# Experts' gate and up computed transposed, from weights that ScalarE copies to a fixed place per tile

## The diff under test

Gate and up are computed with the weights as the stationary operand and x turned as the moving one, in three blocks of at most 128 inner columns each, so that they come out turned and down reads VectorE's product directly. `turn_h`, `h_out` and the buffer `h` go away. ScalarE loads the expert's number too and copies the tile's 704 columns of gate and up weights to `wt`, a place without a register in its address, two tiles ahead. Silu and product run over 384 columns instead of 352. The banks of PSUM that come free make the turned x and the result of down double. Not shown: the names of the signals, and a memset of the part of `h` behind column 352, which falls with it.

```diff
-        xT, sg, h, hT = sb("xT", [P, 2, P]), sb("sg", [P, 2, I]), sb("h", [P, 2, IP]), sb("hT", [P, 2, 3, P])
+        xT, sg, hT = sb("xT", [P, 2, P]), sb("sg", [P, 2, IP]), sb("hT", [P, 2, IP])
+        wt = sb("wt", [P, 2, 2 * I])
...
-        XB, YB = 6, 7
+        XB, YB = 4, 6
...
                 def turn_x(n):
                     b, k = at(n)
                     pe.wait_ge(xs_in[0 if k < G[1] else 1], 16 * (b + 1))
-                    wait(pe, xt_out, n)
-                    pe.transpose(ps[:, XB, 0:P], xs[:, b, k, :], ident).then_inc(xt_ready, 1)
+                    wait(pe, xt_out, n - 1)
+                    pe.transpose(ps[:, XB + n % 2, 0:P], xs[:, b, k, :], ident).then_inc(xt_ready, 1)
 
                 def gate_up(n):
                     wait(pe, xt_out, n + 1)
                     wait(pe, silu_ready, n - 1)
                     wait(pe, h_ready, n - 1)
-                    e = bass.ds(expert[n], 1)
-                    pe.matmul(ps[:, n % 2, 0:I], xT[:, n % 2, :], WE[:, e, 0:I].rearrange("p o i -> p (o i)"), start=True, stop=True)
-                    pe.matmul(ps[:, 2 + n % 2, 0:I], xT[:, n % 2, :], WE[:, e, I:2 * I].rearrange("p o i -> p (o i)"),
-                              start=True, stop=True).then_inc(gu_ready, 1)
-
-                def turn_h(n):
+                    wait(pe, wt_ready, n + 1)
+                    for k in range(2):
+                        for m in range(3):
+                            r = min(P, I - P * m)
+                            ins = pe.matmul(ps[0:r, 2 * k + n % 2, P * m:P * (m + 1)],
+                                            wt[:, n % 2, I * k + P * m:I * k + P * m + r], xT[:, n % 2, :],
+                                            start=True, stop=True)
+                    ins.then_inc(gu_ready, 1)
+
+                def down(n):
                     wait(pe, h_ready, n + 1)
-                    wait(pe, ht_out, n - 1)
-                    for m in range(3):
-                        ins = pe.transpose(ps[:, 4 + n % 2, P * m:P * (m + 1)], h[:, n % 2, P * m:P * (m + 1)], ident)
-                    ins.then_inc(ht_ready, 1)
-
-                def down(n):
-                    wait(pe, ht_out, n + 1)
-                    wait(pe, y_out, n)
+                    wait(pe, y_out, n - 1)
...
-                        ins = pe.matmul(ps[:, YB, 0:P], hT[0:r, n % 2, m, :],
+                        ins = pe.matmul(ps[:, YB + n % 2, 0:P], hT[0:r, n % 2, P * m:P * (m + 1)],
...
                         gate_up(n + 1)
-                    turn_h(n)
                     if n:
                         down(n - 1)
...
-                    act.activation(sg[:, n % 2, :], ps[:, n % 2, 0:I], ACT.Silu).then_inc(silu_ready, 1)
-
-                def h_out(n):
-                    act.wait_ge(ht_ready, n + 1)
-                    wait(act, y_psum, n - 1)
-                    act.activation(hT[:, n % 2, :, :].rearrange("p m k -> p (m k)"), ps[:, 4 + n % 2, 0:IP], ACT.Copy).then_inc(ht_out, 1)
-
+                    act.activation(sg[:, n % 2, :], ps[:, n % 2, 0:IP], ACT.Silu).then_inc(silu_ready, 1)
+
+                def weights_of(n):
+                    b, k = at(n)
+                    if k == 0:
+                        act.wait_ge(ranked, NR * b + OWNERS)
+                    e = bass.ds(act.value_load(OWN[0:1, b, k:k + 1], min_val=0, max_val=E - 1), 1)
+                    wait(act, gu_ready, n - 1)
+                    act.activation(wt[:, n % 2, :], WE[:, e, 0:2 * I].rearrange("p o i -> p (o i)"), ACT.Copy).then_inc(wt_ready, 1)
+
+                weights_of(0)
+                weights_of(1)
                 x_out(0)
                 x_out(1)
                 silu(0)
                 for n in range(N):
                     if n + 2 < N:
                         x_out(n + 2)
+                        weights_of(n + 2)
                     if n + 1 < N:
                         silu(n + 1)
-                    h_out(n)
...
-                    wait(dve, ht_ready, n - 1)
-                    dve.tensor_tensor(h[:, n % 2, 0:I], sg[:, n % 2, :], ps[:, 2 + n % 2, 0:I], ALU.mult).then_inc(h_ready, 1)
+                    wait(dve, y_psum, n - 1)
+                    dve.tensor_tensor(hT[:, n % 2, :], sg[:, n % 2, :], ps[:, 2 + n % 2, 0:IP], ALU.mult).then_inc(h_ready, 1)
```

More of the change, by code:

```diff
@@ L1019, in experts @@
         scattered, xs_in = ([sem("ex_%s%d" % (n, b)) for b in range(2)] for n in ("scattered", "xs_in"))
-        xt_ready, xt_out, gu_ready, silu_ready, h_ready, ht_ready, ht_out, y_psum, y_out = (
-            sem("ex_" + n) for n in "xt_ready xt_out gu_ready silu_ready h_ready ht_ready ht_out y_psum y_out".split())
+        xt_ready, xt_out, gu_ready, silu_ready, h_ready, y_psum, y_out, wt_ready = (
+            sem("ex_" + n) for n in "xt_ready xt_out gu_ready silu_ready h_ready y_psum y_out wt_ready".split())
         ONE_HOT, TOTALS, OFFSETS, ROUNDED, BEGINS, ENDS, PAST, OWNERS, PLACES, NR = 1, 2, 3, 4, 5, 6, 7, 8, 9, 9
@@ L1054, in rank @@
                     small = 2 * P + 64 * b
-                    pe.wait_ge(made, 6)
+                    pe.wait_ge(made, 5)
                     pe.wait_ge(ranked, r + ONE_HOT)
@@ L1169, in x_out @@
                     wait(act, gu_ready, n - 1)
-                    act.activation(xT[:, n % 2, :], ps[:, XB, 0:P], ACT.Copy).then_inc(xt_out, 1)
+                    act.activation(xT[:, n % 2, :], ps[:, XB + n % 2, 0:P], ACT.Copy).then_inc(xt_out, 1)
                 def silu(n):
@@ L1202, in _ @@
                 pool.memset(full[:, :], 1.0).then_inc(made, 1)
-                pool.memset(h[:, :, I:IP], 0.0).then_inc(made, 1)
                 pool.iota(tile_no[:, :], [[1, NT]], base=0, channel_multiplier=0, allow_small_or_imprecise_dtypes=True).then_inc(made, 1)
-                pool.wait_ge(made, 3)
+                pool.wait_ge(made, 2)
                 pool.affine_select(below[:, :], full[:, :], [[1, P]], ALU.is_gt, 0.0, base=0, channel_multiplier=-1).then_inc(made, 1)
@@ L1287, in _ @@
                 then(dve.tensor_reduce(same[:, :], ident.rearrange("p (c e) -> p e c", e=E), AX.X, ALU.add))
-                dve.wait_ge(made, 6)
+                dve.wait_ge(made, 5)
                 then(dve.tensor_tensor(same_below[:, :, :], below[:, :].rearrange("p (c e) -> p c e", e=E),
@@ L1311, in result @@
                     dve.wait_ge(y_psum, n + 1)
-                    dve.tensor_copy(ys[:, b, k, :], ps[:, YB, 0:P]).then_inc(y_out, 1)
+                    dve.tensor_copy(ys[:, b, k, :], ps[:, YB + n % 2, 0:P]).then_inc(y_out, 1)
                 hidden(0)
```

## The computation

```python
logits = xf @ router_w.T
top_vals, top_idx = jax.lax.top_k(logits, TOP_K)          # TOP_K = 2
top_w = jax.nn.softmax(top_vals, axis=-1)
combine = jnp.einsum('tke,tk->te', jax.nn.one_hot(top_idx, E), top_w)
g = jnp.einsum('th,eih->eti', xf, Wg)                     # H = 128, I = 352, E = 8
u = jnp.einsum('th,eih->eti', xf, Wu)
h = jax.nn.silu(g) * u
y = jnp.einsum('eti,ehi->eth', h, Wd)
out = jnp.einsum('te,eth->th', combine, y)
```

## The kernel as it stood

| | before |
|---|---|
| median of 3 runs | 913.45 us (911.78 to 918.84) |
| the profiled execution: time, span | 909.56 us, 907.4 us |
| mean granted clock of TensorE | 0.914 |
| busy over the span: PE, PEld | 759.3 us (84%), 356.6 us (39%) |
| busy over the span: DVE, ACT, POOL | 591.8 (65%), 514.2 (57%), 171.0 us (19%) |
| stretch 328 to 348 us (in the experts' stage): PE, PEld | 20.00, 16.01 us of 20 |
| the same stretch: DVE, ACT, POOL | 7.02, 9.89, 0.00 us of 20 |
| first and last product of down (L1107) | 305.6, 411.3 us |

### One profiled run, no edit

How to read it: one execution, slowest core, us unless ns; L and a number is a source line. 1 busy time by engine, 2 the same in 40 slices (tenths; PEclk the granted TensorE clock), 3 DMA queues, 4 the chain that set the end, 5 groups by cost and what they waited for, 6 DMA issues and landing times. The chain is left out here.

```text
span 907.4 us, 15896 instructions
## 1 busy us (share of the span) xinstructions
PE 759.3 (84%) x5742; PEld 356.6 (39%) x5759; DVE 591.8 (65%) x1201; ACT 514.2 (57%) x1132; POOL 171.0 (19%) x262
## 2 busy tenths in 40 slices
PE   1899999979744899998644889999999999999554
PEld 0555555544322677764320223332232323332321
DVE  4456656652456233375948889898898989891386
ACT  1544434325432444463230578888888888889464
POOL 4012222210017601506450001110101101001010
PEclk9999999999955899999865799999999999999857
DMA  9600000000021431202232110101011111000001
GB/s 311 203 1 1 1 1 1 2 0 1 0 88 47 128 96 37 67 26 58 77 121 89 75 41 12 78 24 70 31 60 41 50 50 41 2 2 2 0 1 46
DMA packets 32028, 44.99 MB, mean 50 GB/s; under 512 B 3488, under 2 KB 26656, under 8 KB 30032
## 3 DMA queue, kind: packets, MB, share of 16 engines
q1 hardware_dynamic: 29248, 37.75, 12.0%
q0 software_dynamic: 2560, 4.41, 1.8%
q10 hardware_dynamic: 144, 1.81, 0.5%
HBM read 31.43 MB, written 12.32 MB: 48 GB/s over the span
## 5 line engine op out<-in xcount | busy, mean ns | idle before, releaser
L1868 DVE TENSOR_REDUCE sa_NM<-ps 128x1 f32<-128x1024 f32 x256 | 300.8, 1215 | 50.5 <-PE ps L1742 48.3
L1828 ACT ACTIVATE sa_arena<-ps 128x512 f32<-128x512 f32 x512 | 270.2, 599 | 51.6 <-PE ps L1760 49.8
L1760 PE MATMUL ps<-sa_QS,sa_KS 75*32 75x512 bf16 x2048 | 158.9, 386 | 11.7 <-DMA sa_QS<-sa_MT 9.3
L1771 PE MATMUL ps<-sa_arena 128*32 128x512 f32 x1024 | 133.4, 596 | 0.3 <-ACT sa_arena L1828 0.2
L1741 PE MATMUL ps<-sa_KS,sa_QS 64*128 64x512 bf16 x256 | 94.2, 407 | 26.2 <-DMA sa_KH<-parts_k 12.9
L1742 PE MATMUL ps<-sa_KH,sa_QH 64*128 64x512 bf16 x256 | 94.3, 407 | 0.0
L1760 PEld LDWEIGHTS ps<-sa_QS,sa_KS 75*32 75x32 bf16 x2048 | 43.8, 94 | 113.4 <-ACT sa_arena L1828 61.5
L1741 PEld LDWEIGHTS ps<-sa_KS,sa_QS 64*128 64x128 bf16 x256 | 22.1, 94 | 121.2 <-issue 66.0
L1307 DVE TENSOR_TENSOR ex_h<-ex_sg,ps 128x352 f32<-128x352 f32 x46 | 23.8, 518 | 67.0 <-ACT ex_sg L1175 60.9
L1689 POOL CAST sa_MP<-sa_NM 128x16 bf16<-128x16 f32 x16 | 3.1, 196 | 246.1 <-DVE sa_NM L1868 246.1
L344 PE MATMUL ps<-WA,ATT 128*128 128x128 f32 x48 | 15.2, 431 | 38.8 <-ACT ATT L300 31.5
(11 more groups left out here) (290 smaller groups left out, 1249.6 us busy)
## 6 DMA issues: line engine op xcount, KB each, us to landing
sa_QS<-parts_q SPq DMA_DIRECT2D x24, 192.0 KB
sa_KS<-parts_k SPq DMA_DIRECT2D x24, 192.0 KB
sa_QH<-parts_q SPq DMA_DIRECT2D x16, 192.0 KB
sorted_x<-zeros SPq DMA_DIRECT2D x2, 1472.0 KB, 11.2
sorted_y<-ex_ys SPq DMA_DIRECT2D x46, 64.0 KB
WE<-pack_b SPq DMA_DIRECT2D x2, 1408.0 KB, 8.5
WC<-pack_c SPq DMA_DIRECT2D x1, 1924.5 KB, 7.3
WA<-pack_a ACTq DMA_DIRECT2D x1, 1766.0 KB, 7.1
```

Source lines behind the costliest of these rows:

```text
L1760: ins = pe.matmul(ps[32 * c:32 * (c + 1), bank(n), :], KS[0:KR, g % NQ, kc // 4, h, k:k + 32], QS[0:KR, g % NQ, u % 2, h, :], start=True, ...
L1771: ins = pe.matmul(ps[32 * h:32 * (h + 1), PV, :], VG[:, (u // 2) % 2, kc, h, :], PR[:, kc % 2, h, :], start=(kc == 0), stop=(kc == KC - 1) ...
L1828: act.activation(PR[:, kc % 2, h, :], ps[:, bank(n), :], ACT.Exp, scale=SCALE).then_inc(ring_used, 1)
L1868: dve.tensor_reduce(NM[:, v % 2, x:x + 1], ps[:, 2 * (t % 2):2 * (t % 2) + 2, :].rearrange("p b n -> p (b n)"), AX.X, ALU.max, negate=True ...
```

## Timing with the edit

About level: a run takes 0.45% less time than it did.

| | before | after |
|---|---|---|
| median | 914.93 us (18 runs) | 910.36 us (18 runs, 905.72 to 915.84) |
| ratio of the times | | 0.9955, 95% interval 0.9937 to 0.9973 |
| the profiled execution: time, span | 909.56, 907.4 us | 911.74, 909.6 us |
| mean granted clock of TensorE | 0.914 | 0.906 |
| stretch 328 to 348 us: PE, PEld | 20.00, 16.01 us | 20.00, 20.00 us |

The kernel became about 0.45% faster, and the profiled execution of after is longer than that of before: single executions differ by more than the change is worth. The profiled execution of before is faster than all 18 timed ones (the fastest took 910.94 us).

The account below looks back on a forecast made before the run. TensorE was taken to bound the experts' stage: 2.29 - 0.33 + 0.16 = 2.12 us per tile, 7.8 us over 46 tiles, let through whole. Predicted 906 us, between 899 and 918.

Parts of the forecast that it names:

- The pace of the stage: Experts' stage: TensorE sets the pace without idle time; a tile falls from 2.29 to 2.12 us, 7.8 us over 46 tiles.
- three turns less: TensorE in each experts' tile: the three turns of the gated rows go away, minus 0.33 us.
- six products instead of two long ones: Gate and up on TensorE: six products of 128 columns, 1.34 us instead of 1.18, plus 0.16 us per tile.
- ScalarE was right: Experts' stage: the 0.8 us load most likely overlaps other work, keeping ScalarE under 2.12 us; without overlap 2.32, gain gone.
- 1.52 us of work per step: ScalarE per tile: copy of 704 columns 0.75 us, x copy 0.28, silu over 384 columns 0.49.
- The next layer starts behind the stage, so I let the gain through whole: Behind the experts' stage: all of the stage's 7.8 us gain reaches the kernel's time.
- The way to slower: ScalarE's load, copy, silu and signals in series, about 2.6 us per tile: 14 us more, 927 us; slower by over 1%: 0.13.

## Looking back

### Why the prediction was right in the stage and too large in the time

- **The pace of the stage was right.** That TensorE sets the pace, and that a step falls from 2.29 to 2.12 us by three turns less (minus 0.33) and six products instead of two long ones (plus 0.16), came out: 2.11 us, with gate and up at 1.33 us where 1.34 was said. In four traces of the old code the stage takes 116.7 to 117.2 us, in five with the new code in it 108.6 to 108.9: 8.3 us less, where 7.8 was forecast. With three turns per step put back into the new code a step took 2.44 us. The shorter step on TensorE, 2.11 us instead of 2.29, is the main cause of the gain, and it is shown. That the sum came so near is in part luck. In the first pair of traces the 36 even steps, from the fifth turn of x to the 41st, took 82.6 us and then 76.0, which is 6.6 us and not 7.8; the first four gave 1.5 us more (9.63 and 8.10), which the prediction had not reckoned, and the last five lost 0.2 (13.95 and 14.14), where ScalarE is late.
- **ScalarE was right.** The question was whether loading the expert's number would add itself to 1.52 us of work per step. It costs 0.37 us of waiting, the copy of the weights 0.79 us (0.75 was estimated), and 0.29 us per step remain free. ScalarE is late near the end of the stage, where its work for the next norm comes between (table loads of 1.28 us, and 1.90 us of waiting for VectorE's statistics): TensorE waits 4.3 us for copied weights in all, 3.7 of it in two waits there (2.3 and 1.4). In a second trace of the new code the granted clock was 0.62 from 388 to 392 us, right behind its wait of 2.3 us for these weights; in no trace of the old code does it fall there.
- **The failed step is the last: "The next layer starts behind the stage, so I let the gain through whole".** What a shorter stage could cost behind it was put at nothing. Of 8.3 us gained in the stage, 4.1 came through in the time (2.5 to 5.8). 906 us was predicted, from a median of 913.45 over three runs; over 18 runs the old code took 914.93 and the new 910.36; the ratios are 0.9955 (0.9937 to 0.9973) and, in a second set of runs, 0.9933 (0.9899 to 0.9967). That is 4 and 6 us, where 8.3 us of 915 would be 0.991, outside the first interval and inside the second. In the first trace of the new code 3.0 us were lost behind the stage: TensorE's clock was at 0.5 for some 7 us at the start of the next layer, VectorE fell behind, and its scaling of rows met GpSimd's memsets (1904 instead of 340 ns). In a second trace of the same code this loss is not there (from the next layer's first turn to the first score product 64.5 us, against 68.0 in the first trace), though the clock fell there too. And the one pair of traces, old code and new, that agree up to the stage (first turn of x at 296.7 us in both) differ by 907.4 - 900.0 = 7.4 us at the end, nearly all of the 7.8 by which their stages differ.
- **What stays open:** where the other 2 to 4 us of the measured times are. The half clock behind the stage is no answer by itself: it is in all four traces of the old code too (0.57 to 0.70 over 4 us), and in the second trace of the new code, which lost nothing there. Filling TensorE's gaps there with turns that nothing reads gave the new code 0.9911, but it gave the old code 0.9967 too, so this doesn't show a loss that only the new code has. Three turns put back into each step lengthened the stage by 13.1 us and the time by 7.6 to 9.6, so there, too, some 4 us of the stage are missing in the time. But with turns added, there or in the old code, some executions ran at a mean granted clock of 0.913 to 0.918, above all those of the old code measured beside them, and no trace shows where. Outside the stage the four traces of the old code last between 790.7 and 802.3 us (span less stage), the two of the new code 800.9 and 791.1: a loss of 2 to 4 us can't be seen in that scatter, nor ruled out.
- **The way to slower did not occur**: it needed 2.6 us per step on ScalarE in series; 0.37 us of the load are seen as waiting, the rest ran beside the copy of x, and 0.29 us per step stayed free.

### What to carry to other kernels

Where one engine is busy without a gap, the steps of its work can be added and subtracted from starts in the timeline; here an even step came out within 0.01 us (2.12 and 2.11). The first and last steps of a stage have other limits and want a sum of their own. What an engine beside it takes on is read from how much it waits afterwards. A gain that is earned in a stage is worth its size only if the stretches behind it keep their length: look there for work that moves against another engine's. Where TensorE's clock falls in a trace of the new code, look at the same place in several traces of the old one before it is called a cost of the change. With a change under 1%, compare marks of several traces of each kernel before a difference outside the changed stage is explained at all.

### What the runs showed of the hardware

- Unchanged code ahead of the stage comes in two lengths, in either kernel: the first turn of x at 296.7 us in two of eleven traces (one of each kernel), at 299.7 to 302.2 in the other nine. In the two the granted clock was 1.00 from 200 to 220 us and 0.59 from 260 to 280, in the nine 0.83 and 0.50.
- GpSimd's memset over 32 partitions (1.80 to 1.84 us) holds up VectorE's scaling from SBUF to SBUF. It leaves VectorE's sums that read PSUM at 0.74 us each (before, 436.4 to 440 us), and the sum of two operands in SBUF at 0.69 us (before, 437.79), as long as without a memset (after, 436.99).
- In the new code float32 weights of 96 columns load in 167 ns, of 128 columns in 196 ns (gate and up); the weights of down, 128 columns each, load in 191 ns on 128 rows and on 96. The Trainium skill, "TensorE: Matmul & The Clock Gate", section "LDWEIGHTS (loading the stationary operand)", has the columns and not the rows set this time; the trace agrees in kind.
- The copy of 704 float32 columns from SBUF to SBUF on ScalarE took 790 ns.
